# A fused alignment and three-layer attention kernel: another order of steps inside the periods

## The edit

Only the order of steps changes, and one VectorE step (`natural_out`, which makes the keep masks) is renamed `keep` so that it stands apart from ScalarE's `natural_out` (the eviction of the natural rows). Where the attending unit is of the first layer (k = 1, 2, 3), the natural transposes come ahead of `scores_1`, `values_out` comes ahead of the exponentials, the maxima of the second half ahead of centering, and `natural_out` behind the exponentials. In all periods `row` goes ahead of the alignment's steps, `align_turn` and its eviction ahead of the evictions of queries, keys and row, `turned` behind `align_turn`, `align_split` behind `row_out`; at k = 3 `align_add` goes behind `encode`.

```diff
                 step("align_sent", closed)
                 step("scores_0", attend)
+                step("values_0", attend)
                 if attend is not None and attend.l == 0:
+
+                    step("natural", project)
+                    step("scores_1", attend)
                     step("spread", feed)
                     step("maxes_0", attend)
+                    step("values_out", attend)
+                    step("exps_0", attend)
+                    step("maxes_1", attend)
+                    step("center", feed)
+                    step("exps_1", attend)
+                    step("natural_out", project)
                 else:
                     step("maxes_0", attend)
                     step("spread", feed)
-                step("values_0", attend)
-                step("scores_1", attend)
-                step("exps_0", attend)
-                step("values_1", attend)
-                if attend is not None and attend.l == 0:
-                    step("center", feed)
-                    step("maxes_1", attend)
-                else:
+                    step("scores_1", attend)
+                    step("exps_0", attend)
+                    step("values_1", attend)
                     step("maxes_1", attend)
                     step("center", feed)
-                step("exps_1", attend)
-                step("natural", project)
+                    step("exps_1", attend)
+                    step("natural", project)
+                    step("natural_out", project)
                 step("align_taken", opened_at(k - 1))
                 step("queries", project)
                 step("norm", feed)
+                step("norm_out", feed)
                 step("align_rest", closing)
-                step("natural_out", project)
-                step("norm_out", feed)
-                step("values_out", attend)
+                step("keep", project)
+                if attend is not None and attend.l > 0:
+                    step("values_out", attend)
                 step("turn_0", attend)
                 step("turn_1", attend)
                 step("turn_2", attend)
                 step("turn_3", attend)
                 step("norm_parts", feed)
-                step("align_split", opening)
-                step("queries_out", project)
                 step("keys", project)
+                step("row", project)
                 if closing is not None:
                     step("normed", feed)
+                step("align_turn", closing)
+                step("align_turn_out", closing)
+                step("queries_out", project)
+                step("keys_out", project)
+                step("row_out", project)
+                step("align_split", opening)
+                if closing is not None:
                     step("turned", attend)
-                step("align_turn", closing)
-                step("keys_out", project)
-                step("align_turn_out", closing)
                 step("align_out", closing)
-                step("row", project)
-                step("row_out", project)
-                step("align_add", closing)
+                if k < 3:
+                    step("align_add", closing)
                 step("align_turned", closing)
                 step("feed", feed)
                 step("feed_out", feed)
...
                 step("encode", feed)
+                if k == 3:
+                    step("align_add", closing)
                 step("mix", attend)
```

More of the change, by code:

```diff
@@ L832, in align_rest, with keep @@
                                   ALU.mult).then_inc(al_p_rd, 1)
-            def natural_out(u):
+            def keep(u):
                 dve.wait_ge(nat_rd, u.n + 1)
@@ L920, in leak @@
                     dve.scalar_tensor_tensor(ff[:, m, :], ff[:, m, :], LEAK, ff[:, m, :], ALU.mult, ALU.max).then_inc(ffl_rd, 1)
-            steps = dict(align_split=align_split, align_probs=align_probs, align_rest=align_rest, natural_out=natural_out, row_out=row_out,
+            steps = dict(align_split=align_split, align_probs=align_probs, align_rest=align_rest, keep=keep, row_out=row_out,
                          mix=mix, spread=spread, center=center, norm_parts=norm_parts, leak=leak)
```

## What the kernel has to compute

```python
scores = einsum('bsd,btd->bst', x, ctx); attn = softmax(scores)
ti = einsum('bst,btd->bsd', attn, ctx)
x = tanh(concat([x, ti]) @ W + b) + x
q, k, v = x, ctx, ctx
for i in range(3):                     # 4 heads of 64
    Q, K, V = relu(q @ Wq + bq), relu(k @ Wk + bk), relu(v @ Wv + bv)
    s = where(key_mask == 0, NEG, Q K^T / sqrt(64))
    o = (softmax(s) * query_mask) @ V + q
    enc = gamma * (o - mean) / (std + 1e-8) + beta
    enc = leaky_relu(enc @ Wff + bff, 0.2) + enc
    q = k = v = enc
```

## The kernel as it stood

| | |
|---|---|
| time, median of 3 runs | 3128.28 us (3125.83 to 3129.32) |
| profiled execution | 3127.64 us, its span 3125.8 us |
| mean granted clock of TensorE | 0.987 |
| TensorE matmul busy | 2889.9 us (92%) |
| VectorE / ScalarE / GpSimd busy | 2209.6 (71%) / 1923.0 (62%) / 1089.3 us (35%) |
| DMA, mean | 17 GB/s |

### One profiled run, no edit

The page is one execution under the profiler, slowest core; times in us unless marked ns, Lnnn a source line. Parts: engine busy times, 40 slices in busy tenths (PEclk is TensorE's granted clock), DMA queues, the critical chain, the costliest instruction groups (busy, mean ns, idle before and its releaser), DMA issues.

```text
span 3125.8 us, 72947 instructions
## 1 busy us (share of the span) xinstructions
PE 2889.9 (92%) x23552; PEld 2635.0 (84%) x23552; DVE 2209.6 (71%) x8029; ACT 1923.0 (62%) x5889; POOL 1089.3 (35%) x1540
## 2 busy tenths in 40 slices
PE   5999999999999999999999999999999999999985
PEld 4888898988888888988888898988888888989884
DVE  4767676767777676767777676767677776767763
ACT  3666565666666666666666665656666665656652
POOL 2333333333333333333333333333333333333321
PEclk9999999999999999999999999999999999999986
DMA  2000000000000000000000000000000000000000
GB/s 79 7 28 1 28 5 24 14 15 22 7 23 7 28 5 24 8 21 14 15 22 7 28 1 28 5 24 14 15 23 7 28 1 28 5 24 13 6 11 4
DMA packets 62461, 52.39 MB, mean 17 GB/s; under 512 B 20450, under 2 KB 62114, under 8 KB 62116
## 3 DMA queue, kind: packets, MB, share of 16 engines
q1 hardware_dynamic: 62116, 47.69, 5.1%
HBM read 30.89 MB, written 16.78 MB: 15 GB/s over the span
## 4 chain that ended last, share of the span: by engine, by line
PE 65%; ACT 11%; issue 8%; DVE 8%; POOL 7%; DMA 0%; DVEq 0%; SPq 0%; POOLq 0%; ACTq 0%
PE ps L582 12%; PE ps L400 11%; PE ps L402 9%; PE ps L401 9%; PE ps L547 8%; PE ps L566 7%; POOL xt_lo L740 2%; PE ps L472 2%; PE ps L592 2%; DVE ff L920 2%; ACT ln_t L710 2%; PE ps L484 2%; POOL std L762 1%; ACT ff L717 1%; ACT kt_raw L675 1%
## 5 line engine op out<-in xcount | busy, mean ns | idle before, releaser
L697 ACT ACTIVATE prob<-ps,nmax 128x256 f32<-128x256 f32 (+1 forms) x1536 | 527.0, 427 | 612.6 <-DVE nmax L853 612.6
L853 DVE TENSOR_REDUCE nmax<-ps 128x2 f32<-128x512 f32 (+1 forms) x768 | 398.0, 560 | 12.9 <-PE ps L547 12.4
L566 PE MATMUL ps<-ident,prob 128*128 128x128 f32 (+1 forms) x2560 | 315.7, 275 | 9.8 <-ACT prob L697 1.9
L843 DVE TENSOR_SCALAR none_keep<-any_keep 128x1 f32<-128x1 f32 x192 | 29.6, 154 | 403.5 <-ACT keep_row L682 403.5
L566 PEld LDWEIGHTS ps<-ident,prob 128*128 128x128 f32 (+1 forms) x2560 | 283.7, 142 | 25.3 <-ACT prob L697 24.9
L762 POOL TENSOR_TENSOR std<-var,half 128x2 f32<-128x2 f32 x192 | 134.7, 701 | 402.7 <-DVE var L867 398.9
L400 PE MATMUL ps<-ln_hi,w_hi 128*128 128x256 f32 x768 | 237.0, 309 | 18.8 <-DVE ln_lo L915 18.8
L859 DVE COPY prob_t<-ps 128x512 f32<-128x512 f32 (+1 forms) x384 | 224.9, 598 | 36.4 <-PE ps L566 28.8
L758 POOL TENSOR_TENSOR kt_a<-kt_raw,keep_row 128x77 f32<-128x77 f32 (+1 forms) x132 | 76.8, 603 | 494.3 <-ACT keep_row L682 485.2
L758 POOL TENSOR_TENSOR kt_c<-kt_raw,keep_row 128x256 f32<-128x256 f32 (+1 forms) x126 | 73.2, 602 | 475.0 <-ACT keep_row L682 475.0
L758 POOL TENSOR_TENSOR kt_b<-kt_raw,keep_row 128x256 f32<-128x256 f32 (+1 forms) x126 | 73.1, 602 | 472.2 <-ACT keep_row L682 472.2
(11 more groups left out here) (246 smaller groups left out, 9159.3 us busy)
## 6 DMA issues: line engine op xcount, KB each, us to landing
out_t<-final SPq DMA_DIRECT2D x64, 256.0 KB, 2.2
xt_a<-in_x_t SPq DMA_DIRECT2D x22, 256.0 KB
xt_b<-in_x_t SPq DMA_DIRECT2D x21, 256.0 KB
xt_c<-in_x_t SPq DMA_DIRECT2D x21, 256.0 KB
prob_t<-in_w_qkvf SPq DMA_DIRECT2D x6, 512.0 KB, 4.2
ct_a<-in_ctx_t SPq DMA_DIRECT2D x22, 77.0 KB
cn_a<-in_ctx_n SPq DMA_DIRECT2D x22, 77.0 KB
ct_b<-in_ctx_t SPq DMA_DIRECT2D x21, 77.0 KB
```

The costliest lines, as they stand in the source:

```text
L566: mm = pe.transpose(bank2(j)[0:n, b, s * P:(s + 1) * P], prob[:, s, j, t:t + n], ident[:])
L697: act.activation(prob[:, s, j, 0:n], bank2(2 * s + j // 2)[:, j % 2, 0:n], ACT.Exp, bias=nmax[:, s, j:j + 1]).then_inc(p_rd, 1)
L853: dve.tensor_reduce(nmax[:, s, 2 * pair:2 * pair + 2], bank2(2 * s + pair)[:, :, 0:n], AX.X, ALU.max, negate=True).then_inc(max_rd, 1)
```

## Measured

The edit saved 3.9% of the run time.

The changed kernel takes 3007.1 us (3005.72 to 3007.64, 4 runs) against 3128.8 us (3125.83 to 3130.18, 4 runs): ratio 0.9612, 95% interval 0.9595 to 0.9628. It is 121.7 us faster; 65 were forecast.

A forecast was written before the change was run, and what follows sets the result against it. TensorE, busy 92% of the span, sets the pace and its waits can be won: 62 + 17 + 15 + 15 = 109 us, against 20 to 25 and 21 us, about 65 us net; 3063 us, range 3035 to 3098.

The forecast's parts named there:

- The alignment's two waits: TensorE's 43.0 us wait for `align_pt` and 18.9 us wait before the alignment's transposes would both vanish: 62 us gained.
- 17 us for the natural rows: Keys of three periods wait 0.3 us each for the natural rows; earlier exponentials and rows remove most: 17 us gained.
- 15 us for `res`: Natural transposes would fill 0.3 to 0.45 us of the first-layer periods' waits for `res`: some 15 us gained.
- 20 to 25 us for `z`: Norm needs `z`, which comes no sooner while TensorE reaches it some 0.4 us earlier, 63 times: 20 to 25 us lost.
- `align_split` behind `row_out`: In the round's first period `ct_lo` would end later, a new TensorE wait of 1.0 us, 21 times: 21 us lost.
- The stall of 1.5 us or more: Two other batch-opening periods stall each time, ScalarE reaching `keep_row` late; with gains half realized, about 3145 us.
- The leak: After the last alignment, `align_add` behind `encode` would cut the leak from 1.69 toward 1.01 us: some 15 us gained.

The follow-up runs named there:

- The first half alone: The changed kernel with everything from `norm_parts` to `align_add` in its old order, so only the first half of periods k = 1, 2, 3 changes: 3039.32 us.
- the alignment's pair alone: The kernel before, with only the alignment's transposes and their eviction ahead of the evictions of queries and keys, `turned` behind them: 3060.99 us.

## Review

### Why the prediction had the direction right and the size wrong

The kernel gained 121.7 us because in the three first-layer periods of a round (k = 1, 2, 3, with scores of 77 columns) the eviction of the alignment's transposes, `align_pt`, now ends 2.2 us sooner. It was the last link of a chain on ScalarE for which TensorE waited. In a period k = 1 it ended 9.68 us into the period before and 7.46 us after, and the period took 16.44 and then 14.22 us. Over the trace, 62 such periods fell by 132.4 us, and the 21 periods behind them, k = 4, gave 20.5 us more. Against this, 20 periods k = 0 grew by 25.1 us and the kernel's start by 8.5 us, most of it from VectorE's split of the next context, put too late: with that step alone at its old place the kernel took 2969.3 us, 37.8 less.

**The alignment's two waits: 62 us forecast.** Putting the transposes and their eviction ahead of the evictions of queries and keys saved 66.2 us by itself. The cause was right; that the size came so near is partly luck. A wait of 0.2 us stayed in place of one of the two (7.8 us in all), and what went cost more than its rows said.

**The first half of the period: 17 us for the natural rows and 15 us for `res`, less 20 to 25 us for `z`, so about 10 us.** This is the step that failed. The first half alone saved 87.9 us. The forecast saw that the exponentials would end 0.9 us sooner, and then counted that only at the next wait, the keys' for the natural rows. But ScalarE works its list in order: exponentials, natural rows, norm, values, `prob_t`, queries, keys, `align_pt`. Before, it had no idle time from the second exponentials to `align_pt`, so what was saved at the head of this chain arrived in full at its end. With the short maxima alone ahead of centering, `align_pt` came 1.06 us sooner, the period was 1.06 us shorter, and the kernel took 3063.3 us, 64.7 less. With the values evicted early alone it took 3105.3 us, 22.7 less. The sum is 87.4. The gain was counted at the first wait that it met, and it was due at the last.

The terms for `res` and `z` cancelled. The natural transposes did fill the waits for `res`, and the norm then waited for `z` instead, as forecast: its weight loads' waits grew by 22.4 us. But its start did not move: 4.29 us into a period k = 1 before, 4.33 us after. So the 15 us were no gain and the 20 to 25 us no loss beside them; all that was won lies behind the norm.

The two parts are not added in full: 66.2 + 87.9 = 154.1 us, while the first-layer periods fell by 132.4, the order of the `row` included. Both shorten the time to the same eviction, and in the changed kernel nothing waits for it any longer: in the period k = 1 it is ready at 1559.74 us and taken at 1559.89. Another 5.4 us of the difference come from the late split. How much the earlier `row` gives in these periods was not tried by itself.

**What a wait costs.** The forecast took waits from the matmuls' rows. Those fell by 75 us from 219.7 to 144.6, the span by 120.0 us, and the rows of the weight loads by 119.6 us, from 404.3 to 284.7. So more than a third of the gain does not show in the matmuls' rows. The Trainium skill, in "Perfetto Trace Analysis", section "Tensor Engine Instruction (MATMUL, LD_WEIGHTS)", says that a TensorE end time is estimated from the instruction's size and not observed. The trace agrees: in a steady run matmuls shown with 0.28 us start 0.12 us apart. In the period k = 1 of before, the transposes of the probabilities waited 0.39 us by their weight loads and not at all by the matmuls, the keys 0.51 and 0.28 us, the alignment's last stage 0.79 and 0.62 us. The weight loads' rows are the better measure here, not an exact one. With the maxima alone moved, 64.7 us were saved, 57.4 by the weight loads and 25.0 by the matmuls; with the alignment's pair alone 66.2, 57.4 and 52.2; with the values alone 22.7, 15.8 and 21.1, where the matmuls come nearer. The Trainium skill, in "Trainium Kernel Development and Optimization", section "Best Practices", would have the distance from the peak judged by the busy share of the weight loads (beside the share of the peak rate reached), not of the matmuls. Here the matmuls were busy 92% of the span before and 95% after, the weight loads 84% and 88%.

**`align_split` behind `row_out`: 21 us against.** The forecast named the wait and its size in the round's first period, 1.0 us; a period k = 0 grew by 1.26 us. The whole cost was larger: with the step back at its old place the kernel took 2969.3 us, 37.8 less. Besides 24.6 us in the periods k = 0 there were 5.4 us in the first-layer periods and 6.2 us ahead of the steady rounds, which the forecast left out. The stall of 1.5 us or more that it feared in the two other periods that open a batch did not come: with the step back, a period k = 1 or 2 was 0.1 us shorter.

**The leak: 15 us.** The size was near, 20.5 us over 21 periods. That GpSimd's addition beside it slowed the leak was right: it took 1.69 us before and 0.76 after, and the next period fell by 0.97 us. But the forecast's usual value of 1.01 us was a leak that the addition still overlapped in part, and the move that it credited, the addition behind `encode`, did little. With the addition back ahead of the leak, the kernel took 3009.7 us, only 2.6 more, within the error, and the leak 1.01 us. The larger part came because the addition started about 1 us ahead of the leak and overlapped only its beginning. With the alignment's pair alone or the first half alone the leak still took 1.69 us, which points to the earlier `row` and its evictions; they were not tried by themselves.

### What to carry to other kernels

On an engine that works through a list in order, time won early in the list is paid at the last thing another engine waits for, as long as the list has no idle time in between. So follow the eviction that ends the chain from the period's start, and do not add up the rows of waits. A row can stay at 41.8 of 43.0 us while the kernel gains 64.7, because the waiting engine arrives sooner as well. Look at TensorE's stalls in its weight loads as well as in its matmuls, compare the two sums with the time, and check the periods one by one. A bundle of moves should be tried step by step: this one held a loss of 38 us inside a gain of 122.

### What the runs showed of the hardware

The leak at the end of a period k = 3 (two passes over 128x256, two inputs in SBUF) took 0.76 us with GpSimd's alignment addition out of its way, 1.01 us when the addition overlapped its first 0.4 us, and 1.69 us when the addition ran beside most of it. The Trainium skill, "GPSIMD Engine Reference", section "1. Specifications", says that GpSimd shares its SBUF interfaces with VectorE, with contention for VectorE instructions that have two SBUF inputs; the trace agrees, and here it costs up to 0.93 us an occurrence.

TensorE's busy time fell by 38.0 us with the same matmuls at the same granted clock, 0.987. So the busy time of matmuls is not work alone. That the rest is the part of each stall that their modelled ends cover fits the rows above (0.28 us shown, 0.12 us apart), and no run shows it apart.
